# A graph network's projection stage: each quad's two stores are issued ahead of the next load instead of behind it

## The chip, the cores and the metric

The kernel runs on one core of one Trainium2 chip. The metric is the device time of one execution in microseconds (us), as a median over runs. The profile is one execution, taken by the hardware profiler.

## The reference

Two graph layers over 50000 nodes of 128 features (f32) and 50000 edges sorted by their target node, each with a residual and a layer norm behind it:

```python
# layer 0: attention over edges and self loops
xl = (x @ Wl).reshape(n, H, C)          # H = 4 heads, C = 32
xr = (x @ Wr).reshape(n, H, C)
m = xl[src] + xr[dst]
logits = einsum('ehc,hc->eh', leaky_relu(m, 0.2), att)
alpha = segment_softmax(logits, dst)
out = segment_sum(alpha * xl[src], dst) + bias_conv
# graph norm over all nodes, elu, x = layernorm(x + ...)
# layer 1, twice: h = tanh(segment_sum(comp[etype] * (h[src] @ basis)) + h @ loop_w + bias)
# x = layernorm(x + h)
```

The change lies in the first step alone: `x @ Wl`, `x @ Wr`, and the logits of the self loops, which are `leaky_relu(xl[n] + xr[n])` times `att` summed by head.

## The kernel before

The program is a row of stages, each closed by a barrier of all engines. The first stage has two halves. The first half, here called the projection, goes over the nodes in 98 quads of four tiles of 128 rows (256 KB each; the last quad is shorter). The second half goes over the edges in 100 rounds, and nothing of its loop starts until `nodes_ready` is raised (line 851): GpSimd raises it when all stores of `xl_d` and `xr_d` have landed and VectorE has done its first addition (line 1768) for all quads.

The projection of one quad q runs like this:

- SyncE's queue loads the quad of x into a ring of three buffers, `work[9]` (`load_own`, line 622). The load of quad q waits until TensorE has turned quad q - 3 (`qt_ps`).
- TensorE turns it, four transposes into PSUM (`turn_own`, line 955). ScalarE copies the turned quad to SBUF (line 1226).
- TensorE multiplies the turned quad with both weight matrices, eight matmuls into two banks (`project_own`, lines 966 and 967). There are two pairs of such banks.
- ScalarE copies the two results to `work[11]` and `work[5]`, rings of three (lines 1233 and 1235). The first copy waits for the stores of quad q - 3 and for VectorE's addition of quad q - 3.
- SyncE's queue stores them to `xl_d` (line 627, behind `ql_cp`) and to `xr_d` (line 630, behind `qr_cp`), in `save_own`.
- VectorE adds the two copies (line 1768) and runs three more operations over 128x512 for the self logits (lines 1688, 1690, 1692).

Each engine works strictly in the order in which its instructions are written. Two of these orders matter here. TensorE's (lines 1028 to 1032) turns a quad ahead of the projection of the one before it:

```python
turn_own(0)
for q in range(QUADS):
    if q + 1 < QUADS:
        turn_own(q + 1)
    project_own(q)
```

SyncE's loads quads 0 to 2 ahead (line 641), waits for some small tables, and then runs the loop of line 651, which the change touches. ScalarE's order is the copy of the turned quad q + 1, and then the two copies of quad q's projections.

Of the kernel before, what the change touches and what calls it, by code (L numbers as in the profile page):

```python
# [156 lines left out]
def gnn_kernel(nc, x, src, dst, etype, Wl, Wr, att, bias_conv, gn_weight, gn_bias, gn_mean_scale,  # L157
               basis, comp, loop_w, bias, out):
    ctx = ExitStack()
    with ctx:  # L160
# [235 lines left out]
        def quad(k, s, width=D):  # L396
            return work[k][:, s * 4 * width:(s + 1) * 4 * width].rearrange("p (t d) -> p t d", d=width)
# [82 lines left out]
        def node_quad(dram, q, tile, load):  # L480
            pairs = []
            whole = min(4, (N - 4 * q * P) // P)
            if whole:
                pairs.append((tile[:, 0:whole, :], dram[4 * q * P:(4 * q + whole) * P, :].rearrange("(t p) d -> p t d", p=P)))
            if whole < quad_tiles(q):
                pairs.append((tile[0:TAIL, whole, :], dram[N - TAIL:N, :]))
            return [(a, b) if load else (b, a) for a, b in pairs]
# [44 lines left out]
        def _(sp):  # L532
# [85 lines left out]
            def load_own(q):  # L618
                if q >= 3:
                    sp.wait_ge(qt_ps, q - 2)  # L620
                for to, part in node_quad(x, q, quad(9, q % 3), True):
                    sp.dma_start(to, part).then_inc(q_in[q % 3], 16)

            def save_own(q):
                sp.wait_ge(ql_cp, q + 1)
                for to, part in node_quad(xl_d, q, quad(11, q % 3), False):
                    sp.dma_start(to, part).then_inc(xl_out[q % 3], 16)
                sp.wait_ge(qr_cp, q + 1)
                for to, part in node_quad(xr_d, q, quad(5, q % 3), False):
                    sp.dma_start(to, part).then_inc(xr_out[q % 3], 16)  # L630
# [18 lines left out]
            sp.wait_ge(pos_ok, 2)  # L649
            sp.dma_start(rel_d, rel_bf[:, :, :].rearrange("i c e -> i (c e)")).then_inc(drop_out, 16)  # L650
            for q in range(QUADS):
                if q + 3 < QUADS:
                    load_own(q + 3)
                save_own(q)
            sp.wait_ge(zero_ok, 1)
            end = addresses(sp, end_at[0:1, 0:1])[0]
            sp.dma_start(w_d[0][bass.ds(end, P), :], work[15][:, 0:WIDE]).then_inc(zero_out, 16)
# [1480 lines left out]
```

## Time and profile before

| | us |
|---|---|
| median of 3 runs | 3397.28 (3390.72 to 3402.98) |
| the profiled execution, its own time | 3390.72 |
| its span in the profile | 3388.9 |

Over the span TensorE's matmuls are busy for 88%, VectorE 73%, ScalarE 51%, GpSimd 49%. These shares are averages over all stages, and the projection is a stretch of its own, from about 36 to 341 us. An engine's time on a line is read from the groups by line, and who waits for whom from the waits; the rows of them that matter are shown in a section below.

### The profile page before, as it was taken

How to read it: one execution, taken by the hardware profiler on the slowest of the kernel's cores; microseconds unless marked ns; L12 is line 12 of the kernel's file. 1: busy time of each engine (PE TensorE's matmuls, PEld its weight loads, DVE VectorE, ACT ScalarE, POOL GpSimd, SP SyncE). 2: the span in 40 equal slices, each digit the busy share in tenths (PEclk: the TensorE clock that was granted, in tenths of full speed). 3: DMA queues.
4: the chain of work that ended last, by engine and by line, in shares of the span. 5: the costliest groups of instructions: out<-in, count | busy, mean ns of one | idle time of the engine just before them, and what ended most of it. 6: DMA issues, size and time to landing. Idle time of an engine off the chain costs nothing.

```text
span 3388.9 us, 68649 instructions
## 1 busy us (share of the span) xinstructions
PE 2979.1 (88%) x17947; PEld 2184.5 (64%) x17947; DVE 2480.9 (73%) x7956; ACT 1716.4 (51%) x4046; POOL 1648.2 (49%) x2010
## 2 busy tenths in 40 slices
PE   4887799999995788799979999979989999987897
PEld 4877688888884555488845555548865555545665
DVE  5999466666664889888867777744447777767998
ACT  2555233333332444499956666634436666654665
POOL 0000555555550122267777777722237777754555
PEclk9999799999997999999989999989989999998999
DMA  5998677767773888689933333349963333338998
GB/s 142 281 274 251 147 167 165 167 165 165 168 164 81 238 240 242 208 279 292 290 99 103 104 103 104 102 145 301 297 224 100 103 104 105 103 93 279 330 331 270
DMA packets 804343, 637.66 MB, mean 188 GB/s; under 512 B 81661, under 2 KB 682066, under 8 KB 803954
## 3 DMA queue, kind: packets, MB, share of 16 engines
q1 hardware_dynamic: 599874, 396.49, 41.2%
q0 software_dynamic: 54208, 130.20, 14.3%
q10 hardware_dynamic: 149872, 106.57, 10.4%
q8 instruction: 149, 2.44, 0.3%
q14 instruction: 240, 1.97, 0.2%
HBM read 398.80 MB, written 234.13 MB: 187 GB/s over the span
## 4 chain that ended last, share of the span: by engine, by line
PE 24%; DVE 23%; POOL 23%; issue 13%; ACT 8%; DMA 6%; SPq 2%; ACTq 1%; DVEq 0%; POOLq 0%
POOL work L900 22%; PE bank L981 5%; ACT work L1371 4%; PE bank L978 3%; PE bank L991 3%; PE bank L992 3%; PE bank L1179 3%; DMA work<-w_d 3%; PE bank L1186 3%; DVE work L1768 2%; DVE work L1688 2%; DVE work L1690 2%; DVE self_logit L1692 2%; ACT work L1363 1%; DVE work L2075 1%
## 5 line engine op out<-in xcount | busy, mean ns | idle before, releaser
L2023 DVE SCALAR_TENSOR_TENSOR work<-bank,coef,work 128x128 f32<-128x128 f32 x2400 | 674.0, 343 | 244.8 <-ACT work L1405 241.2
L1132 PE MATMUL bank<-basis_s,work 128*128 128x512 f32 x1600 | 757.3, 596 | 1.5 <-ACT work L1398 1.5
L858 POOL DMA_INDIRECT work<-xl_d,slot_src x400 | 382.9, 957 | 626.4 <-issue 425.3
L900 POOL DMA_INDIRECT work<-x_d,slot_src x400 | 385.1, 963 | 126.3 <-issue 121.6
L900 POOL DMA_INDIRECT work<-h_d,slot_src x400 | 383.4, 958 | 123.8 <-issue 121.6
L1405 ACT ACTIVATE work<-bank,coef 128x128 f32<-128x128 f32 x800 | 295.3, 369 | 225.3 <-PE bank L1132 225.3
L1132 PEld LDWEIGHTS bank<-basis_s,work 128*128 128x128 f32 x1600 | 275.1, 192 | 197.3 <-issue 193.6
L1143 PEld LDWEIGHTS bank<-work 128*126 128x126 f32 x1600 | 207.7, 189 | 101.6 <-issue 100.9
L1186 PEld LDWEIGHTS bank<-work 128*128 128x128 f32 x1552 | 204.4, 192 | 96.8 <-issue 92.0
L1179 PE MATMUL bank<-work,loop_s 128*128 128x512 f32 x392 | 211.3, 621 | 29.1 <-ACT work L1445 27.9
L872 POOL DMA_DIRECT2D conv_d<-work x99 | 74.0, 751 | 330.7 <-DVE work L1912 321.0
L981 PE MATMUL bank<-work 112*128 112x63 f32 (+1 forms) x1600 | 226.4, 264 | 0.0
L1123 PEld LDWEIGHTS bank<-ident,work 128*128 128x128 f32 x800 | 85.5, 142 | 207.6 <-DMA work<-x_d,slot_src 91.2
L981 PEld LDWEIGHTS bank<-work 112*128 112x128 f32 x1600 | 215.7, 195 | 0.0
L1143 PE MATMUL bank<-work 128*126 128x128 f32 x1600 | 209.7, 274 | 5.6 <-ACT work L1411 3.2
L978 PE MATMUL bank<-ident,work 128*128 128x128 f32 x800 | 180.2, 308 | 36.7 <-DMA work<-xl_d,slot_src 21.9
L1445 ACT ACTIVATE work<-bank 128x512 f32<-128x512 f32 x196 | 115.0, 587 | 182.7 <-issue 152.7
L1186 PE MATMUL bank<-work 128*128 128x128 f32 x1552 | 205.6, 276 | 1.6 <-DMA work<-w_d 1.6
L1241 ACT ACTIVATE work<-bank 128x512 f32<-128x512 f32 x100 | 59.8, 598 | 272.9 <-PE bank L981 268.1
L1069 PE MATMUL bank<-work,ones 128*128 128x512 f32 x392 | 178.7, 600 | 3.6 <-ACT work L1322 3.6
L1104 PE MATMUL bank<-work,ident 128*128 128x128 f32 (+1 forms) x782 | 161.9, 289 | 22.7 <-DVE work L1973 22.7
L1258 ACT ACTIVATE work<-bank 126x274 f32<-126x274 f32 x200 | 69.1, 398 | 212.5 <-DMA w_d<-work 109.4
(278 smaller groups left out, 6832.5 us busy)
## 6 DMA issues: line engine op xcount, KB each, us to landing
w_d<-work SPq DMA_DIRECT2D x800, 62.5 KB
work<-in_x_dram SPq DMA_DIRECT2D x194, 256.0 KB, 4.2
work<-x_d SPq DMA_DIRECT2D x194, 256.0 KB, 4.5
w_d<-work SPq DMA_DIRECT2D x400, 66.9 KB
work<-w_d SPq DMA_DIRECT2D x398, 64.0 KB, 3.4
work<-w_d ACTq DMA_DIRECT2D x390, 64.0 KB, 3.4
xl_d<-work SPq DMA_DIRECT2D x97, 256.0 KB, 2.9
xr_d<-work SPq DMA_DIRECT2D x97, 256.0 KB, 3.5
```

The costliest lines, as they stand in the source:

```text
L858: pool.indirect_dma_start(gathered(i)[:, c, :], None, xl_d, bass.IndirectOffsetOnAxis(ap=slot_src[:, a:a + 1], axis=0)).then_inc(e_in[i % ...
L900: pool.indirect_dma_start(quad(0, i % 3)[:, c, :], None, (x1_d, h1_d)[l], bass.IndirectOffsetOnAxis(ap=slot_src[:, a:a + 1], axis=0)).then ...
L978: pe.matmul(both[:, c * P:(c + 1) * P], gathered(i)[:, c, :], ident[:, :], start=True, stop=False, skip_group_check=True)
L981: last = pe.matmul(both[:, c * P + 1 + a:c * P + 1 + b], window(h, i)[0:WINDOW, c, :], turned_pick(i)[:, c, a:b], start=False, stop=h == 1 ...
L1069: last = pe.matmul(psum[b][:, 0:whole * D], ones[:, :], rows[:, 0:whole, :].rearrange("p t d -> p (t d)"), start=False, stop=False, skip_g ...
L1104: pe.matmul(to[0:rows, at], ident[0:rows, 0:rows], skip_rows(q)[0:rows, t, :], start=True, stop=False)
L1132: pe.matmul(psum[YBANKS[k % 5]][:, :], quad(1, i % 2)[:, c, :], basis_s[:, l, :, :].rearrange("k b n -> k (b n)"), start=True, stop=True). ...
L1143: last = pe.matmul(psum[5 + c // per_bank][0:SLOTS, o:o + width], quad(4, i % 3, SLOTS)[:, c, :], quad(2, i % 3, width)[:, c, :], start=Tr ...
L1179: pe.matmul(to[:, 0:m], loop_s[:, l, :], work[7][:, (q % 2) * 512:(q % 2) * 512 + m], start=True, stop=False, skip_group_check=True)
L1186: last = pe.matmul(at, packed(q, D)[:, t, :], sel.rearrange("r (t p) -> r t p", t=4), start=False, stop=t == n - 1, skip_group_check=True)
L1405: act.activation(quad(2, i % 3, width)[:, c, 0:D], psum[YBANKS[k % 5]][:, 0:D], ACT.Copy, scale=coef[:, i, l, c, 0:1]).then_inc(r["first"], 1)
L2023: ins = dve.scalar_tensor_tensor(o, psum[YBANKS[k % 5]][:, b * D:(b + 1) * D], coef[:, i, l, c, b:b + 1], o, ALU.mult, ALU.add)
```

## The change

The two calls in the loop of SyncE change places. Before, step q of the loop issued the load of quad q + 3 and then the two stores of quad q; now it issues the two stores of quad q and then the load of quad q + 3. Waits, buffers, sizes and the number of transfers stay as they are.

```diff
             for q in range(QUADS):
+                save_own(q)
                 if q + 3 < QUADS:
                     load_own(q + 3)
-                save_own(q)
```

## Rows read from the trace of the kernel before

**Rows 1.** Stretch; busy (count) of PE, PEld, DVE, ACT, POOL; clock, DMA share, GB/s.
```profile
100.00:300.00 200.00, 169.29 (x1394) 158.56 (x1395) 190.52 (x277) 110.66 (x208) 0.00 (x0) 0.99 0.97 273
```

**Rows 2.** Timeline, VectorE's addition: of quad 0, and of quad 97, the last.
```profile
59.17 0.69 DVE L1768 TENSOR_TENSOR work<-work 128x512 f32<-128x512 f32 x1
...
339.89 0.69 DVE L1768 TENSOR_TENSOR work<-work 128x512 f32<-128x512 f32 x1
```

**Rows 3.** Waits (total us, times, longest), 59 to 343; SyncE's queue, 34 to 343.
```profile
ACT work L1233 <- DVE work L1768: 76.3, 58, 2.2
...
PE bank L955 <- DMA work<-in_x_dram: 44.2, 67, 2.7
...
SPq L627 <- ACT work L1233: 125.0, 94, 4.2
...
SPq L622 <- PE bank L955: 3.8, 5, 1.6
```

**Rows 4.** Timeline around the turn of quad 48, which waited for its load.
```profile
178.63 0.60 ACT L1233 ACTIVATE work<-bank 128x512 f32<-128x512 f32 x1 [1.31 <-DVE work L1768]
...
180.21 0.57 SPq L622 DMA_DIRECT2D work<-in_x_dram  x1
...
182.49 0.61 ACT L1226 ACTIVATE work<-bank 128x512 f32<-128x512 f32 x1
...
185.46 0.66 PE L955 MATMUL bank<-ident,work 128*128 128x128 f32 x4 [1.95 <-DMA work<-in_x_dram]
...
187.94 0.60 ACT L1233 ACTIVATE work<-bank 128x512 f32<-128x512 f32 x1 [1.19 <-PE bank L967]
...
190.20 0.60 ACT L1233 ACTIVATE work<-bank 128x512 f32<-128x512 f32 x1 [0.68 <-PE bank L967]
```

**Rows 5.** Line 622, the load of a quad: issue to landing, all 99.
```profile
DMA to landing us min/median/max: 2.9/3.9/6.0
```

**Rows 6.** Timeline, a load issued after a pause of the queue, and its turn.
```profile
84.89 0.55 SPq L622 DMA_DIRECT2D work<-in_x_dram  x1
...
88.31 0.66 PE L955 MATMUL bank<-ident,work 128*128 128x128 f32 x4 [0.60 <-DMA work<-in_x_dram]
```

**Rows 7.** Timeline of the two turns that found TensorE's clock low or falling.
```profile
79.19 1.03 PE L955 MATMUL bank<-ident,work 128*128 128x128 f32 x4 [2.72 <-DMA work<-in_x_dram]
...
83.31 0.60 ACT L1233 ACTIVATE work<-bank 128x512 f32<-128x512 f32 x1 [2.45 <-PE bank L967]
...
289.81 0.66 PE L955 MATMUL bank<-ident,work 128*128 128x128 f32 x4 [2.01 <-DMA work<-in_x_dram]
...
293.36 0.60 ACT L1233 ACTIVATE work<-bank 128x512 f32<-128x512 f32 x1 [2.25 <-PE bank L967]
```

**Rows 8.** The stretch of the first of them, columns as in rows 1.
```profile
79.00:82.00 3.00, 2.81 (x14) 2.81 (x15) 2.86 (x5) 0.60 (x1) 0.00 (x0) 0.55 0.98 274
```

**Rows 9.** Timeline of the start: loads 3 and 4, turn 3, projection 2.
```profile
48.43 0.40 SPq L622 DMA_DIRECT2D work<-in_x_dram  x1
...
49.99 0.69 SPq L622 DMA_DIRECT2D work<-in_x_dram  x1
...
52.19 1.11 PE L955 MATMUL bank<-ident,work 128*128 128x128 f32 x4 [5.08 <-DMA work<-in_x_dram]
...
56.20 0.60 ACT L1233 ACTIVATE work<-bank 128x512 f32<-128x512 f32 x1 [2.26 <-PE bank L967]
```

**Rows 10.** Timeline of the end: last projection, then the second half.
```profile
332.01 0.60 ACT L1233 ACTIVATE work<-bank 128x512 f32<-128x512 f32 x1 [1.21 <-DVE work L1768]
...
341.62 1.29 POOL L858 DMA_INDIRECT work<-xl_d,slot_src  x1 [331.55 <-issue]
...
343.67 0.42 SPq L616 DMA_DIRECT2D work<-rel_d  x1
```

**Rows 11.** Line 630, the stores of xr: first and last start, then landing.
```profile
L630 SPq DMA_DIRECT2D xr_d<-work x99: 378/422/1387, 49.4 to 334.0; - x99
...
DMA to landing us min/median/max: 1.6/3.5/5.6
```

## The prediction

> **What bounds the kernel now.** I read the share of engines in the stretch, then the timeline of VectorE, then the waits, then the timeline of single quads. The reader is to see in them two things that nearly balance: an engine that never pauses, and behind it a loop of latency that is only a little shorter.
>
> The engine is VectorE. It is busy for 190.5 of 200 us, with the DMA engines at 0.97 and TensorE's matmuls at 169.3 [rows 1]. Between the addition of quad 0 and that of quad 97 lie 280.72 us, so one quad takes 280.72 / 97 = 2.894 us [rows 2]. The additions come at that step over the whole stretch; no wait of TensorE for a load reaches them. The DMA engines' load is near too: 768 KB (786,432 bytes) for each quad at the 273 GB/s of [rows 1] are 2.88 us. But that is a rate that VectorE sets: it is the additions whose distance never changes, and ScalarE waited 58 times for them, 76.3 us [rows 3].
>
> The loop of latency is what decides about this change. Call T(q) the start of ScalarE's first copy of quad q's projections. SyncE's queue stands at the store of xl for 125.0 us, waiting for exactly this copy [rows 3], so T(q) is the clock of the queue: the two stores follow it and the next load follows the stores. From T(44) = 178.63 to the load issued behind the stores of quad 44 it takes 1.58 us [rows 4]. That load is the one of quad 48. It lands 3.9 us later in the median, 2.9 to 6.0 [rows 5]. From the start of the turn to the copy of the projection that follows it on TensorE it takes 187.94 - 185.46 = 2.48 us [rows 4].
>
> Which projection follows matters most. TensorE turns quad q + 1 ahead of the projection of quad q, in order. The turned quad 47 was copied by 182.49 + 0.61 = 183.10, ready to be projected; still its projection came only after the turn of quad 48, at 185.46, which had waited 1.95 us for its load; its copy is T(47) = 187.94 [rows 4]. So a load that is late holds up the projection of the quad before it. The loop is: T(44), load of 48, turn of 48, T(47). It advances three quads and takes 1.58 + 5.25 + 2.48 = 9.31 us here, and 1.58 + 3.9 + 2.48 = 7.96 at the median landing, which is 2.65 us a quad. This is under VectorE's 2.894, and the projections run up to three quads ahead of VectorE; that is why late loads cost nothing now.
>
> **The change, part by part.** It removes and adds no instruction. The waits of the moved load are already fulfilled: behind the stores of quad q, quad q has long been turned. What moves is the load: the one issued behind the stores of quad q is now that of quad q + 3 and not that of q + 4. Nothing is queued behind a new wait for longer than before, save by one thing: every load, measured by its own quad, starts one step later.
>
> With that the loop becomes T(q), load of q + 3, turn of q + 3, T(q + 2). It advances two quads, not three, in the same three pieces. The terms:
>
> - T to the issue of the load: 1.58 us [rows 4]. The pieces are ScalarE's first copy, the issue of two stores and ScalarE's second copy; none changes.
> - Landing. The bounds are 2.9 (the shortest of 99) and 3.9 (the median, with the DMA engines at 0.97) [rows 1, 5]. With fewer bytes per us the loads queue less behind the stores; a load issued after a pause of the queue was turned 88.31 - 84.89 = 3.42 us later [rows 6]. The two quads of a loop's turn follow each other closely and share the queue in part, so I take 3.6.
> - Turn to T: 2.48 us [rows 4].
>
> Two quads then take 1.58 + 3.6 + 2.48 = 7.66 us, or 3.83 a quad, which is above the 2.894 of VectorE. VectorE's cover is gone; it will wait for ScalarE.
>
> **TensorE's clock** is the fourth term. It works 187.94 to 190.20, 2.26 us, on a quad [rows 4], 4.5 in 7.66, so that it idles 3.1 us in each pair of quads, in one or two pieces. After a wait of 2.72 us for a load the turn took 1.03 and T came 83.31 - 79.19 = 4.12 us after its start, 1.64 more than 2.48; the granted clock of that stretch was 0.55, so the lower level, 1.2 GHz, for most of it [rows 7, 8]. After 2.01 us of waiting the turn began at full speed, but T came 293.36 - 289.81 = 3.55 later, so the clock fell on the way [rows 7]. After 1.95 us it did not fall [rows 4]. The waits to come are of about that length. I take the loss of 1.64 in four of ten pairs, so 0.66 a pair, 0.33 a quad; its ends are none and all of them. Sum: 3.83 + 0.33 = 4.16 us a quad.
>
> The Trainium skill (TensorE: Matmul & The Clock Gate, "HAM oscillation") describes a matmul kernel in which the wait for DMA ahead of each burst let the clock fall, so that each burst began at half rate. Were it so here, each pair would pay the 1.64; that is the third rival below.
>
> **The start.** Before, load 3 is issued at 48.43 and load 4 at 49.99, and between them lie the two stores of quad 0 [rows 9]. Now load 3 comes behind these stores, 1.1 us later (the 1.56 between the two loads less the load's own 0.4). The turn of quad 3 came 3.76 us after its load and T(2) = 56.20 came 4.01 after the turn [rows 9]; T(2) becomes 57.3. From there the new loop: load of 5 at 57.3 + 1.58 = 58.9, turn near 62.4 after 3.5, T(4) = 64.8.
>
> **The sum.** T(97) = 64.8 + 93 x 4.16 = 451.7. VectorE has no backlog now; what ends last is the landing of the final stores. Before, the last of them started at 334.0, which is 2.0 after T(97) = 332.01, and such a short store lands in 1.6 [rows 10, 11], so 3.6 after T(97): 455.3. The second half waited before for VectorE's last addition, which ended at 339.89 + 0.69 = 340.6 (GpSimd's gathers start at 341.62) [rows 2, 10]. It now starts 455.3 - 340.6 = 114.7 us later. Nothing covers this: the gathers and the loads of the windows and of rel_d all wait for the same semaphore, and VectorE's last three operations lie beside the load of rel_d that starts at 343.67 [rows 10]. All later stages are as they were. 3390.7 + 114.7 = 3505 us against the profiled execution's own time. The median of the runs is 6.6 us above that execution, and the forecast may lie as much above; I keep 3505.
>
> **The rivals.**
>
> *No change.* If a load that comes late held up only its own quad's projection, the loop would still be three quads for 7.96 us, 2.65 a quad, and VectorE would hide the change: 3391 us. The order of the engines' loops speaks against it, and the turned quad 47 that stood ready for over 2 us [rows 4]. It decides if the loop stays under 2 x 2.894 = 5.8 us per pair, for which the load would have to land in 1.7; none of 99 did. 5 in 100.
>
> *Faster.* SyncE's queue stood at the load, waiting for a turn, 5 times for 3.8 us [rows 3], and behind it stood stores. Stores ahead of loads would free the rings of `work[11]` and `work[5]` earlier, and less traffic could also help. All that can be gained so is 3.8 us, to 3387, and only if the stores, not VectorE's fixed step, bounded the stage. 2 in 100.
>
> *The clock falls in every pair.* (7.66 + 1.64) / 2 = 4.65 a quad; T(97) = 64.8 + 432.5 = 497.3, the second half 160 us later: 3551 us. For it speaks the wait of 2.01 us that was already enough once [rows 7]; against it the one of 1.95 that was not [rows 4]. 17 in 100.
>
> *The load lands fast.* At 2.9 us for each load and without loss of clock, 6.96 / 2 = 3.48 a quad; T(97) = 388.4, 51 us later: 3442 us. Against it stands that even after a pause it was 3.42 [rows 6]. 8 in 100. The Trainium skill (DMA: Bandwidth & Descriptors, "Latency and other measured facts") states that a lighter load of the memory makes the fixed part of a transfer smaller; by its fit in "Anatomy of one DMA", made for another way of issue, 256 KB would be an estimated 2.6 us and the stage 37 us longer; no row here shows a load that short.
>
> **How the numbers follow.** The forecast, a loop of two quads with a partly lost clock, has 68 in 100. Its own range: no loss of clock gives 3.83 a quad, 84 us and 3475; landings of 3.9 with the clock lost in half of the pairs give (7.96 + 0.82) / 2 = 4.39 a quad, 136 us and 3527. The range reaches from 3450, most of the way to the fast landing, to 3555, which takes in the clock lost in every pair. About 0.3% is what a measurement of this kernel can tell from no change, some 10 us. Slower has the forecast and two rivals, 93 in 100; same 5; faster 2.
>
> **What the profile of the changed kernel would show.** VectorE's additions at a step of about 4 us in place of 2.894, in pairs. ScalarE's copy of line 1233 no longer waiting for line 1768 but for line 967. TensorE waiting for the load at line 955 for well over 100 us. The load still issued 1.6 us after T, landing in 3.4 to 3.7. A DMA share near 0.7. The second half starting over 80 us later and as long as it was. Turns of 1.0 us in some pairs. I am wrong if VectorE's step stays at 2.894, and wrong in size if the landing or the share of slow turns is another one.

## The result, and the profile after

| | before | after |
|---|---|---|
| median, us | 3396.74 (3390.72 to 3402.98, 4 runs) | 3512.23 (3499.35 to 3522.06, 4 runs) |
| ratio, 95% interval | | 1.0338 (1.0298 to 1.0379) |
| the profiled execution, us | 3390.72 | 3512.0 |

The change costs 115 us. The forecast was 3505 within 3450 to 3555, with 93 in 100 for slower. The second time of the profiled execution is its own; its span is 3510.2.

The stretch from 100 to 300 us of the changed kernel, in the columns of [rows 1] (matmul, weight load, VectorE, ScalarE, GpSimd, granted clock, DMA share, GB/s):

```profile
100.00:300.00 200.00, 132.31 (x950) 125.67 (x949) 128.17 (x187) 77.71 (x142) 0.00 (x0) 0.90 0.66 184
```

VectorE was busy for 190.5 of these 200 us [rows 1] and now is for 128.2. The DMA engines fell from 0.97 to 0.66. No engine is near its limit: a stage bound by VectorE has become one bound by a chain of waits. The waits between 59 and 455 us, and then SyncE's own, say the same:

```profile
PE bank L955 <- DMA work<-in_x_dram: 134.5, 71, 3.5
ACT work L1233 <- PE bank L967: 131.5, 95, 2.7
DVE work L1768 <- ACT work L1235: 118.1, 63, 4.6
...
SPq L627 <- ACT work L1233: 245.0, 93, 6.3
```

VectorE never waited for ScalarE's copies between 59 and 343 us before; now it does for 118.1 us, about the size of the whole loss. TensorE's wait for the load of x has gone from 44.2 us to 134.5 and SyncE's for the copy from 125.0 to 245.0 [rows 3]. Each line is one link of the same loop: SyncE waits for ScalarE, ScalarE for TensorE, TensorE for the load that SyncE has not issued yet.

The loop itself, in the timeline of the changed kernel, with quads 50 to 54:

```profile
256.99 0.60 ACT L1233 ACTIVATE work<-bank 128x512 f32<-128x512 f32 x1 [1.19 <-PE bank L967]
...
258.57 0.56 SPq L622 DMA_DIRECT2D work<-in_x_dram  x1
...
261.41 0.60 ACT L1233 ACTIVATE work<-bank 128x512 f32<-128x512 f32 x1 [1.19 <-PE bank L967]
...
262.11 0.66 PE L955 MATMUL bank<-ident,work 128*128 128x128 f32 x4 [0.73 <-DMA work<-in_x_dram]
...
262.99 0.56 SPq L622 DMA_DIRECT2D work<-in_x_dram  x1
...
264.59 0.60 ACT L1233 ACTIVATE work<-bank 128x512 f32<-128x512 f32 x1 [1.19 <-PE bank L967]
...
268.03 1.11 PE L955 MATMUL bank<-ident,work 128*128 128x128 f32 x4 [3.48 <-DMA work<-in_x_dram]
...
271.89 0.60 ACT L1233 ACTIVATE work<-bank 128x512 f32<-128x512 f32 x1 [2.11 <-PE bank L967]
```

T(50) = 256.99. The load issued 1.58 us later is that of quad 53; it is turned at 262.11, 3.54 after its issue; 2.48 later T(52) = 264.59. The chain returns to itself after two quads, in 7.60 us, where [rows 4] show the same chain over three. The other chain starts at T(51) = 261.41: its load took 5.04 us to the turn, TensorE had waited 3.48 us, the turn was slow (1.11 instead of 0.66), and T(53) came 10.48 us after T(51). The stage has pairs of both kinds.

The landing of all 99 loads, in the form of [rows 5]:

```profile
DMA to landing us min/median/max: 2.9/3.5/5.0
```

The end of the stage in the changed kernel, beside [rows 10]:

```profile
452.55 0.60 ACT L1233 ACTIVATE work<-bank 128x512 f32<-128x512 f32 x1 [0.70 <-PE bank L967]
...
454.10 0.95 SPq L630 DMA_DIRECT2D xr_d<-work  x2
...
455.46 0.69 DVE L1768 TENSOR_TENSOR work<-work 128x512 f32<-128x512 f32 x1
...
457.30 1.30 POOL L858 DMA_INDIRECT work<-xl_d,slot_src  x1 [446.96 <-issue]
```

GpSimd's first gather starts at 457.30, before at 341.62 [rows 10]: 115.7 us later. Two things end there almost together: the last store starts at 454.6 and, with the 1.6 us that the shortest store took to land, is there near 456.2, and VectorE's last addition ends at 455.46 + 0.69 = 456.15. So VectorE still had a backlog of some 2 us, which the forecast put at nothing; it cost nothing. The span is 121.3 us longer (3510.2 against 3388.9), so that 5.6 us lie behind this point, which is less than either kernel's runs differ among each other. The loss is this stage's.

### The profile page after: what moved, and what is told of

It is laid out like the page before. It is cut to its first block, busy times and chain, and to the rows that moved or that the text cites. A ratio compares the mean times of both kernels' runs of the same rounds, so it can differ in the third digit from the quotient of the medians.

```text
span 3510.2 us, 68649 instructions
## 1 busy us (share of the span) xinstructions
PE 3011.9 (86%) x17947; PEld 2215.3 (63%) x17947; DVE 2482.2 (71%) x7956; ACT 1716.1 (49%) x4046; POOL 1647.1 (47%) x2010
## 4 chain that ended last, share of the span: by engine, by line
PE 28%; POOL 22%; issue 12%; DVE 12%; DMA 11%; ACT 9%; ACTq 3%; SPq 2%; DVEq 0%; POOLq 0%
POOL work L900 22%; DMA work<-in_x_dram 5%; PE bank L981 4%; ACT work L1371 4%; PE bank L978 3%; DMA work<-w_d 3%; PE bank L1179 3%; PE bank L1186 3%; PE bank L991 3%; PE bank L992 3%; PE bank L967 2%; PE bank L966 2%; ACT work L1363 1%; ACTq L463 1%; DVE seg_max L1726 1%
## 5 line engine op out<-in xcount | busy, mean ns | idle before, releaser
L978 PE MATMUL bank<-ident,work 128*128 128x128 f32 x800 | 179.7, 307 | 30.5 <-DMA work<-xl_d,slot_src 15.7
L1445 ACT ACTIVATE work<-bank 128x512 f32<-128x512 f32 x196 | 114.7, 585 | 185.3 <-issue 161.4
L955 PE MATMUL bank<-ident,work 128*128 128x128 f32 x392 | 72.6, 315 | 149.1 <-DMA work<-in_x_dram 148.9
```

The source lines that it names most:

```text
L978: pe.matmul(both[:, c * P:(c + 1) * P], gathered(i)[:, c, :], ident[:, :], start=True, stop=False, skip_group_check=True)
```

## The experiments

Twelve kernels were run in three groups, each on one chip. The kernel before differs by up to 14 us between chips, so each run is compared with it on its own chip: 3382.63 us in the first group (load_middle, load_head, projection_first, filler), 3388.58 in the second (changed_again, loads_own_queue, less_vector_before, filler_two), 3387.07 in the third (the other four). T(q) is as in the prediction, and "the step" is the mean distance of T from quad 4 to quad 96; it is 2.90 us in the kernel before. For the changed kernel it was 4.18 us in the first profile and 4.20 in the one on the chip of the second group.

| kernel | median, us | ratio (95% interval) | step, us |
|---|---|---|---|
| changed_again | 3506.12 | 1.0344 (1.0324 to 1.0365) | 4.20 |
| load_middle | 3446.44 | 1.0197 (1.0175 to 1.0220) | 3.62 |
| load_head | 3417.60 | 1.0110 (1.0092 to 1.0128) | 3.23 |
| loads_own_queue | 3387.97 | 0.9998 (0.9989 to 1.0008) | 2.89 |
| projection_first | 3432.81 | 1.0154 (1.0137 to 1.0171) | 3.48 |
| projection_first_before | 3407.04 | 1.0064 (1.0045 to 1.0083) | 3.19 |
| less_vector_before | 3366.59 | 0.9928 (0.9909 to 0.9947) | 2.75 |
| less_vector_after | 3500.71 | 1.0327 (1.0309 to 1.0345) | 4.17 |
| filler | 3493.83 | 1.0325 (1.0302 to 1.0347) | 4.12 |
| filler_two | 3501.34 | 1.0338 (1.0310 to 1.0366) | 4.09 |
| linear_part | 3419.95 | 1.0095 (1.0082 to 1.0108) | 3.28 |
| linear_own_queue | 3410.95 | 1.0064 (1.0052 to 1.0076) | 3.20 |

### The changed kernel again

> The changed kernel itself, on the same chip as the runs beside it, so that they can be compared with it directly. The ratio to the kernel before should again be 1.030 to 1.038.

The ratio came out as 1.0344, so that the runs beside it can be read against 3506.

### Is the time the loop's? The load is moved within the step

If the loop is T, issue of the load, landing, turn, next T but one, the step must fall by half of what is taken from the piece between T and the load. Two kernels shorten that piece. In both the load is still that of quad q + 3, as in the changed kernel.

```diff
 def save_own(q):                      # load_middle
     sp.wait_ge(ql_cp, q + 1)
     sp.dma_start(xl_d of quad q)
+    load_own(q + 3)
     sp.wait_ge(qr_cp, q + 1)
     sp.dma_start(xr_d of quad q)
```

> The load of quad q + 3 stands between the store of xl and the store of xr of quad q, so it is issued some 1.1 us after T(q) and not 1.6, with one store ahead of it and not two. The loop of two quads gives 1.1 + 3.2 to 3.4 (landing) + 2.48 = 6.8 to 7.0 us, 3.4 to 3.5 a quad, and with a fifth of the pairs at the low clock 3.5 to 3.65, against 4.21 in the changed kernel. Median near 3450 us, 3435 to 3470. Rival (the order of stores and loads in the queue costs bandwidth, or the clock is the whole cost): no step with the position of the load; it stays at 3500 or falls all the way to before.

```diff
 def save_own(q):                      # load_head
     sp.wait_ge(ql_cp, q + 1)
+    load_own(q + 3)
     sp.dma_start(xl_d of quad q)
```

> The load of quad q + 3 is issued right when ScalarE's first copy of quad q is done, ahead of both stores: 0.62 us after T(q), landing in 2.9 to 3.1. The loop of two quads gives 0.62 + 3.0 + 2.48 = 6.1 us, 3.05 a quad, just above VectorE's 2.894, with waits of TensorE too short for the clock to fall. Median near 3410 us, 3400 to 3430, although each load is issued for a quad one step nearer than before. Rival (the ring's lost step itself costs, whatever the latency): 3480 or more. Rival (no loop, VectorE hides it): equal to before within 0.2%.

Read from the timelines of the three, for all quads from quad 6 on whose turn waited for its load (turn to T is the value of most of them, that of the high clock):

| kernel | T to load | load to turn, mean | turn to T | half of the sum | step |
|---|---|---|---|---|---|
| changed kernel | 1.61 | 3.75 | 2.48 | 3.92 | 4.18 |
| load_middle | 1.03 | 3.48 | 2.48 | 3.50 | 3.62 |
| load_head | 0.62 | 3.25 | 2.48 | 3.18 | 3.23 |

The step follows the loop, with a rest that shrinks together with the waits (26, 8 and 3 turns after which T came over 3 us later). Over all 92 quads, slow turns and turns that found their load landed included, the three pieces are 1.61 + 3.96 + 2.83 us in the changed kernel, and half of that is 4.20, the step. What the 3.92 leaves out are the slow turns and the turns whose load had landed before TensorE came to them. load_middle came out as expected: a step within 3.5 to 3.65, and 64 us over its chip's kernel before, where 38 to 73 had been put. load_head's step was expected at 3.05; it was 3.23, since the load still took 3.25 us and not 3.0 to be turned, and its excess over before was 35 us where about 13, at most 33, were expected. Its timeline shows how close the loop is to VectorE's step by then:

```profile
153.85 0.60 ACT L1233 ACTIVATE work<-bank 128x512 f32<-128x512 f32 x1 [1.00 <-PE bank L967]
...
154.48 0.37 SPq L622 DMA_DIRECT2D work<-in_x_dram  x1
...
157.70 0.66 PE L955 MATMUL bank<-ident,work 128*128 128x128 f32 x4 [0.40 <-DMA work<-in_x_dram]
...
160.18 0.60 ACT L1233 ACTIVATE work<-bank 128x512 f32<-128x512 f32 x1 [1.19 <-PE bank L967]
```

Two quads in 6.33 us, against 7.60 in the changed kernel.

### Is it the ring, or the order of stores and loads? The loads get a queue of their own

The diff below is shortened: SyncE's three loads ahead of its loop go as well, and TensorE's waits take the loads' new semaphore.

```diff
-            if q + 3 < QUADS:         # SyncE: stores alone
-                load_own(q + 3)
+for q in range(QUADS):                # GpSimd
+    if q >= 3:
+        pool.wait_ge(qt_ps, q - 2)
+    pool.dma_start(x of quad q, into work[9]).then_inc(e_in[q % 3], 16)
```

> The changed kernel's stores in SyncE's queue and all loads of x issued by GpSimd, each as soon as the quad three before it is turned, so that no load stands behind a store or a copy of ScalarE. The ring stays three deep. Loop theory: the chain from T to the load is cut; turn, issue and landing are under 6 us for three quads, VectorE's 2.894 bounds again: the time of the kernel before within 0.4%. Rival (a ring used one step less deep, or stores first in the queue, is what costs): stays over 1.02.

0.9998 of before. The ring is three deep, the stores stand first in their queue, and the time is back. The timeline shows why: GpSimd issues a load 0.9 us after the turn that freed its buffer, ahead of the copy T that SyncE had to wait for. ScalarE waits for VectorE again (line 1771 is the addition of line 1768 there, and 1236 the copy of line 1233).

```profile
200.57 0.60 PE L958 MATMUL bank<-ident,work 128*128 128x128 f32 x4
201.47 0.75 POOL L849 DMA_DIRECT2D work<-in_x_dram  x1 [2.15 <-PE bank L958]
...
202.84 0.60 ACT L1236 ACTIVATE work<-bank 128x512 f32<-128x512 f32 x1 [1.32 <-DVE work L1771]
```

So a ring of three is deep enough, with the stores issued as in the changed kernel. What costs is that the load stands in order behind a wait that it does not need. This run also takes loads and stores into two queues; load_head keeps them in one and points the same way, with some 80 of the 115 us gone once the load has only ScalarE's first copy ahead of it.

### What TensorE's order has to do with it

```diff
 for q in range(QUADS):                # TensorE
-    if q + 1 < QUADS:
-        turn_own(q + 1)
     project_own(q)
+    if q + 1 < QUADS:
+        turn_own(q + 1)
```

> The changed kernel, with TensorE's order turned round: the projection of quad q ahead of the turn of quad q + 1, so that a late load no longer stands in front of a projection on TensorE. ScalarE still copies the turned quad q + 1 ahead of quad q's projections. Turn (0.70), copy (0.61 and 0.07) and projection (1.8) then follow each other, 3.2 us a quad; the loop over load and ScalarE's copy gives (1.58 + 3.6 + 1.31) / 2 = 3.25. So 3.2 to 3.4 a quad instead of 4.21: median near 3425, 3410 to 3445. Rival (TensorE's order has nothing to do with it; the load is late for its own quad): no gain, or slower than 3512, since turn, copy and projection now stand in line.

> The kernel before, with TensorE's projection of quad q ahead of the turn of quad q + 1. Now turn, copy and projection stand in line, 3.2 us a quad by the rows of the same order in the changed kernel (3.17 between undisturbed steps), and the load is issued one step earlier, so late landings are covered: 3.17 to 3.25 a quad, 27 to 36 us over before, 1.008 to 1.011, below the 1.0154 of the changed kernel in that order. Then the change would cost only 15 to 25 us in that order and not 115. Rival (the change costs the same in any order): 1.015 less 0.034, faster than before.

With this order the change costs 1.0154 / 1.0064, 0.9% or some 30 us, not 115. The kernel before in this order lost 20 us where 27 to 36 were expected, and the changed one 50 us where 13 to 48 were, since its mean step was 3.48 and not 3.2 to 3.4; so the change still costs 30 us here, and not the 15 to 25 expected. The undisturbed step of 3.17 us in the changed kernel in this order, and what a late load does to it:

```profile
157.14 0.59 ACT L1233 ACTIVATE work<-bank 128x512 f32<-128x512 f32 x1
...
158.71 0.56 SPq L622 DMA_DIRECT2D work<-in_x_dram  x1
...
160.31 0.59 ACT L1233 ACTIVATE work<-bank 128x512 f32<-128x512 f32 x1
...
163.94 0.66 PE L955 MATMUL bank<-ident,work 128*128 128x128 f32 x4 [1.43 <-DMA work<-in_x_dram]
...
165.13 0.59 ACT L1233 ACTIVATE work<-bank 128x512 f32<-128x512 f32 x1
```

The step is 3.17 in 70 of 92 quads, and 4.82 where this load is late; the mean is 3.48. The rows also show that the loop still advances two quads. The load issued at 158.71, behind T = 157.14, is turned at 163.94, and T comes 1.19 us after this turn, at 165.13, two quads on. TensorE no longer holds the projection back, but ScalarE's order does: it copies the turned quad q + 1 ahead of the projections of quad q. So what the other order took away is 1.29 us of the turn to T (2.48 to 1.19), and not the lost quad: ScalarE's order alone is enough to make the loop one of two quads. No run turned both round, so that the third quad would then come back is not shown.

With 1.6 + 3.6 + 1.19 the loop takes 3.2 a quad, as much as turn, copy and projection in line, so that only late loads show: 17 turns waited for theirs, 4.98 us after its issue in the mean, and the steps over these 17 hold 24 of the 29 us by which the stage exceeds 3.17 a quad. In the kernel before in this order the load is issued one quad earlier, no turn from quad 6 on waits for it, and the mean is 3.19. Both kernels have the same order of work on TensorE, so the 0.9% is what the earlier load is worth when turn and projection stand in line. That this order does not beat the written one in the kernel before (1.0064) shows what turning ahead buys: the turned quad's copy hides.

### What bounded the kernel before, and does VectorE still count?

The same line is left out of both kernels: the multiplication by the attention vector in the self logits, so their values come out without it.

```diff
-st.did(dve.tensor_tensor(m_quad, m_quad, over_tiles(att_ps, P, 4), ALU.mult))
-st.wait()
```

> The kernel before, without VectorE's multiplication by the attention vector at line 1690 in the self logits (0.69 us a quad; that part of the result is left out). If VectorE's 2.894 a quad bounds the projection of the kernel before, the step falls, but only to what stands right behind it: the loop over three quads, 2.65 to 2.85 a quad by landings of 3.9 to 4.5, or the DMA engines, which were at 0.97. So 4 to 20 us less than before. Rival (VectorE is the bound with room behind it): 2.17 a quad, 70 us less.

> The changed kernel without VectorE's multiplication at line 1690 (part of the self logits left out), the same cut that took 22 us from the kernel before. Loop theory: VectorE already waits in the changed kernel, so the cut takes nothing: 1.030 to 1.038 of before, within 6 us of the changed kernel but for the end of the stage. Rival (VectorE's work still counts): 15 us or more below the changed kernel.

In the kernel before this takes off 22 us and not 70. The step falls from 2.90 to 2.75 only, 14 us over the stage. Some 3 us more come from its start (T(4) at 59.91 and not 62.87) and 5 from its end, where the first gather starts 4.8 us after T(97) and not 9.6, since VectorE's backlog is nearly gone. VectorE was the bound, with another one right behind it:

```profile
100.00:300.00 200.00, 172.01 (x1447) 162.79 (x1447) 150.54 (x219) 116.60 (x217) 0.00 (x0) 1.00 1.02 288
```

The DMA share stands at 1.02 by the profile's count, and the loop is there too: T to the load 1.60, load to the turn 4.13 for the 47 turns that waited, turn to T 2.48, and a third of that is 2.74, the step that was measured. Whether the DMA engines, by the longer landing, or the loop bounds here is not told apart. The 22 us are a little more than the 4 to 20 expected. In the changed kernel it gives 1.0327 against 1.0344, with intervals that overlap: VectorE's work no longer counts there.

### What the clock costs

The changed kernel got matmuls that nothing reads ahead of the wait of each turn, to keep TensorE busy while it waits: five (filler) or two (filler_two).

```diff
 def turn_own(q):
+    if q >= 4:
+        for _ in range(5):
+            pe.matmul(psum[6][:, 0:P], ident, ident, start=True, stop=True)
     pe.wait_ge(q_in[q % 3], ...)
```

> The changed kernel, with five matmuls more on TensorE ahead of each turn's wait for its load (identity by identity into a bank that nothing reads), 1.1 us a quad at the high clock. They lie in time in which TensorE waits anyway, and keep its clock up. Loop theory: turns of 1.0 us vanish, the step falls from 4.21 to (1.61 + 3.75 + 2.48) / 2 = 3.92 us a quad, 27 us less: median near 3485, 3470 to 3497. Rival (the low clock is most of the 115 us): under 3440. Rival (the clock costs nothing here, or the added matmuls are in the way): 3510 or more.

> As the run with five added matmuls, with two ahead of each turn's wait (0.45 us a quad). Five kept the clock up (3 slow turns instead of 26) but took only 0.10 of 4.21 us from the step, since they also stand in front of turns whose load has already landed. If the low clock costs what its slow turns show (26 x 1.4 = 36 us), two matmuls, which are less in the way, should get more of it back where they still keep the clock up: 10 to 25 us under the changed kernel on the same chip. Rival (the time at the low clock is time in which TensorE would wait for the next load anyway): within 8 us of the changed kernel, like the run with five.

The turns after which T came over 3 us later went from 26 to 3 with five and to 10 with two (28 in the changed kernel beside it), but the stage gained little: the first gather started at 449.75 and 446.74 us, where the changed kernel had 457.30 and 460.64 in its two profiles. The medians gained less than their intervals: 1.0325 and 1.0338 against 1.0338 and 1.0344. For five, 3470 to 3497 was expected and 3493.83 came, but on a chip whose kernel before was 14 us faster than the one that the figure was made for; in ratio the expected 27 us did not come. For two, 10 to 25 us were expected; the median is 4.8 us below the changed kernel of the same chip, which is the rival's answer (within 8 us). The granted clock was high again with five:

```profile
100.00:300.00 200.00, 170.75 (x1468) 165.70 (x1468) 134.62 (x197) 82.26 (x147) 0.00 (x0) 0.99 0.70 194
```

It rose from 0.90 to 0.99 and TensorE has 38 us more of matmuls here for it. The three pieces of the loop, over all 92 quads, show where the gain went. The changed kernel has 1.61 + 3.96 + 2.83, the one with five matmuls 1.60 + 4.13 + 2.51. The turn to T became 0.32 shorter, which is 0.16 a quad and 15 us; the load to the turn became 0.17 longer, which takes 8 us of them back. A load that a turn waited for took 3.56 us to it in both kernels where no packet of the kind told of in the last section lay beside it; with one beside it 4.65 and 4.72, and the kernel with five matmuls has 21 of these where the changed kernel has 12.

So the clock's direct part of the changed kernel's step is half of 2.83 - 2.48, 0.17 a quad or 16 us. It may cost more by keeping TensorE at work when the next load has already landed; the most that it can be in all is the rest of 0.26 between half of the sum and the step, 24 us. Where in between stays open.

### A version that beats both?

The run without the multiplication pointed at 22 us to be had if one of VectorE's four operations could go. leaky(m) is 0.2 m + 0.8 max(m, 0), and the first part is linear in x, so TensorE can sum it. The diff below is shortened: ScalarE copies the sums out four times in the stage, and VectorE adds them once at its end.

```diff
 for t in range(4):                    # TensorE
     pe.matmul(left[:, at], turned quad, w_lr[:, 0:D])
+    pe.matmul(psum[6][four columns], turned quad, w_att[:, :])   # w_att: 128 x 4
     pe.matmul(right[:, at], turned quad, w_lr[:, D:2 * D])
-m = max(0.2 * m, m); m = m * att      # VectorE
+m = max(m, 0) * (0.8 * att)
```

> The kernel before, with one of VectorE's four operations a quad replaced: leaky(m) = 0.2 m + 0.8 max(m, 0), the linear part is summed by TensorE as four more matmuls a quad with four columns of weights, and VectorE adds, does max and multiplication in one operation, and reduces: 2.17 us a quad. TensorE then has 2.26 us plus four small matmuls with weight loads of 0.11 to 0.2 us each, 2.7 to 3.06, and the loop of three quads gets 0.4 to 0.8 longer. The gain of the cut alone was 22 us. If the small matmuls cost 0.11, 2.76 to 2.8 a quad and 8 to 15 us less than before; if 0.2, no gain or some us slower.

The second kernel has the loads in GpSimd's queue as well.

> As linear_part, and the loads of x issued by GpSimd as soon as a buffer is free, so that the loop over the load's latency is cut. What is left is TensorE's work (2.7 to 3.06 a quad) and the DMA engines (some 2.75, by the cut kernel at 288 GB/s). 2.75 to 2.9 a quad: 0 to 15 us less than before, and at least as fast as linear_part. If it is slower than linear_part, GpSimd's way of issuing costs the stores time.

Both are slower than before, 1.0095 and 1.0064. VectorE's work fell, and TensorE became the bound:

```profile
100.00:300.00 200.00, 192.04 (x1705) 189.91 (x1705) 125.96 (x183) 97.66 (x186) 0.00 (x0) 1.00 0.86 240
```

192.0 of 200 us are matmuls. In the timeline of linear_part the copies T stand at 181.12 and 184.23, 3.11 us apart; a quad took 2.26 before [rows 4], so four matmuls with four columns each took 0.85, 0.21 apiece, as much as the 0.22 of one with 128 columns. That is just above the 0.11 to 0.2 expected, and 3.11 or 3.12 is the step of 74 of the 92 quads; the mean is 3.28. The kernel took 33 us more than before, which is more than the "some us" put down for that end. The one with the loads in GpSimd's queue was as fast as linear_part at least, as expected, but 24 us slower than before, where 0 to 15 us less were expected. Leaving aside the one whose multiplication was left out, no kernel was faster than the kernel before; loads_own_queue equals it.

## Why the prediction was right, and which of its terms missed

- **VectorE bounds the stage before**: shown by the run without its multiplication, with the addition that the next bound stands only 0.15 us a quad behind.
- **The loop shrinks from three quads to two**: shown. In the changed kernel it is seen piece by piece, the step follows the piece that is shortened, and the loss vanishes when the load leaves the queue. The reason given for the two, TensorE's order, is half of it: with that order turned round the loop still advances two quads, now by ScalarE's order, and only the turn to T is shorter, 1.19 us.
- **T to the load, 1.58**: 1.61. **Turn to T, 2.48**: 2.48 wherever the clock is high.
- **Landing, taken as 3.6**: the mean from issue to turn was 3.75, the median 3.54; the difference is twelve loads of 4.2 to 5.0 us, of which the prediction has nothing.
- **The clock, 0.33 a quad or 31 us**: the size was a guess and was not confirmed. The forecast put a loss of 1.64 us in four of ten pairs. 26 of 92 turns were slow, in 20 or 26 of the 46 pairs, by how one pairs the quads, and by 1.12 us each in the mean. The turn-to-T times exceed 2.48 by 32 us in sum, but each of them lies in only one of the two chains, odd quads or even ones, so the direct part is half of that, 16 us. Half of the sum without the clock is 3.92 and the step 4.18, so that 0.26 or 24 us is the most that it can be.
- **Start**: T(2) at 58.2 for 57.3 and T(4) at 65.8 for 64.8. **End**: T(97) at 452.55 for 451.7; the last stores start at 454.6 and land in about 1.6, with the end of VectorE's last addition beside it, so the second half starts where it was put, 115.7 us later for 114.7.
- **The rivals**: "no change" fell with the first run. The fast landing did not come (3.5 in the median). The clock fell in about half of the pairs and not in every one. That stores first could gain did not come either: the changed kernel is slower, and with the stores alone in SyncE's queue (loads_own_queue) the time is that of before.
- The sum of 3505 and the median of 3512 are as close as they are by luck in part. Two terms missed in opposite ways: the landing was 0.15 us longer per load, 7 us over the stage, and the low clock as a term of the step was 0.26 at most and not 0.33.

## What to carry to other kernels

In a queue that works in order, a load has to stand ahead of any wait that it does not need itself; count how many steps the loop "wait, load, use, next wait" advances, and divide its time by that number, not by the depth of the ring. The number also depends on the order in the engines behind the load: if in any of them the wait for the next tile stands ahead of work on this one, one step of the ring is gone. Here TensorE and ScalarE both had that order, and turning TensorE's alone did not bring the step back. Before giving work of one engine to another, read how far the next bound is: here it was 5% of the step, and a matmul of four columns cost as much as one of 128.

## What the runs showed that was not expected

Every waited load of the changed kernel that took over 4.2 us to its turn, twelve of them, some 25 us or a multiple apart, coincides with a packet of the instruction queue q8. The one for quad 54 was issued at 262.99 and turned at 268.03; the DMA queues between 264 and 265 us (packets, MB, share of the engines' time):

```profile
q1 hardware_dynamic: 453, 0.23, 91.4%
q8 instruction: 1, 0.02, 5.5%
```

In the kernel before the load of quad 84, issued at 284.40 and turned at 289.81 after the wait of [rows 7], has the same packet beside it, between 287 and 288 us:

```profile
q8 instruction: 1, 0.02, 6.9%
```

5.5% and 6.9% of the time of 16 engines in 1 us are 0.9 and 1.1 us of one of them. Over its other waited loads the changed kernel's mean was 3.56 us, so the twelve came about 1.1 us later each, as long as one such packet takes. The likely reason, which no row shows, is that a load has parts on every engine and is complete only with the last of them. With eleven of the twelve T came over 3 us after the turn. The kernel before has such loads as well (24 waited loads with a packet beside them, 4.48 us to the turn, 3.85 for the other 43) and covers them with the third quad of its loop.

No run took the packets away, but the one with five more matmuls a quad has more instructions and more packets. First the changed kernel from 55 to 452 us, then this one from 55 to 445:

```profile
q8 instruction: 16, 0.26, 0.3%
```
```profile
q8 instruction: 22, 0.36, 0.4%
```

Its waited loads with a packet beside them went from 12 to 21, at 4.72 us, while the other 28 stayed at 3.56. In the changed kernel with the projection first, 15 of the 17 turns that waited had a packet beside their load. So number and place of the late loads follow the packets in three kernels. That the packets are the cause is still inferred from this, as no run changed them alone. If they are, a loop bound by the latency of its loads pays for added instructions even where the engine that runs them has time to spare.
